# Scan conditions at other places, causal masks on the diagonal blocks after the scores, earlier sigmoids, and 8-bit rounding in three passes

## The diff under test

It differs from the kernel before in these points. Conditions are given to other steps: condition 0 of batch 1 is computed ahead of layer 0, condition 2 of batch 1 ahead of layer 1, and the last two steps of layer 0 and the last four of layer 1 have none; the layer inputs have three buffers instead of two. The first key projection goes to another bank, ahead of the query projection. The projections for batch 1 move from step 2 to steps 0 (query) and 1 (key). The masks are added behind the scores, on the two diagonal blocks of each head. The sigmoids of batches 0 and 1 come in step 13 of layer 0, with two table loads, and their conditions before the last residual. The 8-bit rounding takes three passes, with a second scaled copy made by ScalarE, and the residual behind it moves from GpSimd to VectorE. The first projections of layer 1 are issued before the last 8-bit product.

```diff
             r = 2 * b + u // 2
-            if L and r == 2 * B - 1:
-                return None
-            i, bb = (0, r + 1) if r < B - 1 else (1, r - B + 1) if r < 2 * B - 1 else (2, 0)
-            n = 1 + r + 2 * B * L
-            return i + 2 * L, bb, n, n % 2
+            n = (2, 2 * B + 2)[L] + r
+            i, bb = (((0, 2), (0, 3), (1, 0), (1, 1), (1, 2), (1, 3), (2, 0), None),
+                     ((2, 2), (2, 3), (3, 0), (3, 1), (3, 2), (3, 3), None, None))[L][r] or (None, None)
+            return None if i is None else (i, bb, n, n % 2)
         Q_MIN, DEN_SCALE = 2.0 ** -33, 2.0 ** -24
+        STEP8 = 2.0 ** -20
...
                .then_inc(sem("gmax_x"), 1)
-            for b in range(B):
-                eng.wait_ge(sem("y8_made"), b + 1)
-                eng.tensor_tensor(x[:, :, tok(b)], x[:, :, tok(b)], y8[:, :, tok(b)], ALU.add).then_inc(sem("x_res_8"), 1)
...
             inverse(0)
+            spread_decay(0, 1, 1, 1)
+            bonus_exp(0, 1, 1, 1)
...
                                              bias=bias, scale=vec[:, V_MASK + par:V_MASK + par + 1])
+                        if 2 * c + par < 2 * NC - 1:
+                            ins.then_inc(sem(f"q_part_{L}"), 1)
...
             def k_out(L, b):
+                src = OB if b == 0 else PJ
...
                     bias = vec[:, V_BK + c:V_BK + c + 1] if L == 0 else 0.0
-                    ins = eng.activation(k_sb[:, b % 2, c, :], PJ[:, c * T:(c + 1) * T], ACT.Identity, bias=bias)
+                    ins = eng.activation(k_sb[:, b % 2, c, :], src[:, c * T:(c + 1) * T], ACT.Identity, bias=bias)
...
             def attention(L):
+                k_out(L, 0)
                 q_out(L, 0)
-                k_out(L, 0)
+                inverse((1, 2 * B + 1)[L])
...
                             bonus_exp(i, bb, n, buf)
-                        if b == 0 and u == 2:
-                            q_out(L, 1)
...
                             inverse(n)
-                        if b == 0 and u == 2:
-                            k_out(L, 1)
-                        if 0 < b < B - 1 and u == 0:
+                        if b < B - 1 and u == 0:
                             q_out(L, b + 1)
-                        if 0 < b < B - 1 and u == 1:
+                        if b < B - 1 and u == 1:
...
                             v_out(L, b + 1)
+                        if L == 0 and b == B - 1 and u == 1:
+                            for done in range(B - 2):
+                                sigmoid_x(L, done)
+                            eng.preload_act_table_set("natural_log_exp_and_others")
...
                 if L == 0:
-                    for done in range(B - 1):
-                        sigmoid_x(L, done)
+                    sigmoid_x(L, B - 2)
...
             for b in range(B):
+                if b == 0:
+                    eng.wait_ge(sem("inv_low"), 1)
+                eng.activation(x_low[:, :, tok(b)], c_all[:, :, tok(b)], ACT.Copy, scale=inv_low[:, 0:1])
...
             eng.preload_act_table_set("natural_log_exp_and_others")
+            spread_decay(2, 1, 2 * B + 1, 1)
+            bonus_exp(2, 1, 2 * B + 1, 1)
...
         def _(eng):
-            def project(b, w, n_out):
+            def project(dst, b, w, n_out):
...
                     for k in range(NC):
-                        ins = eng.matmul(PJ[:, c * T:(c + 1) * T], w[:, k, c * P:(c + 1) * P], cst[:, b % 2, k, :],
+                        ins = eng.matmul(dst[:, c * T:(c + 1) * T], w[:, k, c * P:(c + 1) * P], cst[:, b % 3, k, :],
...
+            def input_of(L, b):
+                if L and b == 0:
+                    eng.wait_ge(sem("c_ready_1"), 1)
+                else:
+                    eng.wait_ge(sem("ratio_made"), b + 1 + 2 * B * L)
             def q_mm(L, b):
+                input_of(L, b)
+                if b:
+                    eng.wait_ge(sem(f"v_out_{L}"), b)
+                project(PJ, b, wq[L], f"q_mm_{L}")
+            def k_mm(L, b):
...
                     eng.wait_ge(sem(f"w{L}_in"), 64)
-                    if L:
-                        eng.wait_ge(sem("c_ready_1"), 1)
-                    else:
-                        eng.wait_ge(sem("ratio_made"), 1)
+                    input_of(L, b)
                 else:
-                    eng.wait_ge(sem("ratio_made"), b + 1 + 2 * B * L)
-                    eng.wait_ge(sem(f"v_out_{L}"), b)
-                project(b, wq[L], f"q_mm_{L}")
-            def k_mm(L, b):
-                eng.wait_ge(sem(f"q_out_{L}"), b + 1)
-                project(b, wk[L], f"k_mm_{L}")
+                    eng.wait_ge(sem(f"q_out_{L}"), b + 1)
+                project(OB if b == 0 else PJ, b, wk[L], f"k_mm_{L}")
             def v_mm(L, b):
-                eng.wait_ge(sem(f"k_out_{L}"), b + 1)
+                eng.wait_ge(sem(f"q_out_{L}" if b == 0 else f"k_out_{L}"), b + 1)
...
                     for k in range(NC):
-                        ins = eng.matmul(PJ[:, t * C:(t + 1) * C], cst[:, b % 2, k, t * P:(t + 1) * P], wv[L][:, k, :],
+                        ins = eng.matmul(PJ[:, t * C:(t + 1) * C], cst[:, b % 3, k, t * P:(t + 1) * P], wv[L][:, k, :],
...
+            def mask_diagonals(turned):
+                for i in range(HPT):
+                    for lo in (0, 2 * P):
+                        ins = eng.matmul(S[:, i, lo:lo + P], ident_b[:, :], causal_b[:, turned, :], start=False,
+                                         stop=lo > 0, skip_group_check=True)
+                return ins
...
                     eng.wait_ge(sem(f"k_out_{L}"), b + 1)
+                if v == 0:
+                    eng.wait_ge(sem(f"q_part_{L}"), 1)
+                if v == 1:
+                    eng.wait_ge(sem(f"q_out_{L}"), 1)
...
                     eng.wait_ge(sem(f"exp_{L}"), v - 1)
-                for i in range(HPT):
-                    eng.matmul(S[:, i, 0:3 * P], ident_b[:, :], causal_b[:, 0, :], start=True, stop=False)
...
                         rows = slice(i * SLOT, (i + 1) * SLOT)
-                        ins = eng.matmul(S[:, i, cols], q_sb[rows, b % 2, u, st * P:(st + 1) * P],
-                                         k_sb[rows, b % 2, u // 2, 0:P * (st + 1)], start=False, stop=st == 1)
-                ins.then_inc(sem(f"score_{L}"), 1)
+                        eng.matmul(S[:, i, cols], q_sb[rows, b % 2, u, st * P:(st + 1) * P],
+                                   k_sb[rows, b % 2, u // 2, 0:P * (st + 1)], start=st == 0, stop=False,
+                                   skip_group_check=True)
+                mask_diagonals(0).then_inc(sem(f"score_{L}"), 1)
...
                 eng.wait_ge(sem(f"neg_out_{L}"), v + 1)
-                for i in range(HPT):
-                    eng.matmul(S[:, i, 0:3 * P], ident_b[:, :], causal_b[:, 1, :], start=True, stop=False)
...
                         eng.matmul(S[:, i, cols], k_sb[rows, b % 2, u // 2, kt * P:(kt + 1) * P],
-                                   q_sb[rows, b % 2, u, q_cols], start=False, stop=False)
+                                   q_sb[rows, b % 2, u, q_cols], start=kt == 0, stop=False, skip_group_check=True)
...
                         rows = slice(i * SLOT, (i + 1) * SLOT)
-                        ins = eng.matmul(S[:, i, cols], pick[rows, :], neg_rows[rows, v % 2, q_cols], start=False,
-                                         stop=kt == 1)
-                ins.then_inc(sem(f"turned_score_{L}"), 1)
+                        eng.matmul(S[:, i, cols], pick[rows, :], neg_rows[rows, v % 2, q_cols], start=False, stop=False,
+                                   skip_group_check=True)
+                mask_diagonals(1).then_inc(sem(f"turned_score_{L}"), 1)
...
             def attention(L):
-                q_mm(L, 0)
-                k_mm(L, 0)
+                if L == 0:
+                    k_mm(0, 0)
+                    q_mm(0, 0)
...
                             pv(L, v - 1)
-                        if b == 0 and u == 2:
-                            q_mm(L, 1)
...
                             neg_mm(L, v + 1)
-                        if 0 < b < B - 1 and u == 0:
+                        if b < B - 1 and u == 0:
                             q_mm(L, b + 1)
-                        if 0 < b < B - 1 and u == 1 or b == 0 and u == 2:
+                        if b < B - 1 and u == 1:
...
             for b in range(B):
+                if b == B - 1:
+                    k_mm(1, 0)
+                    q_mm(1, 0)
...
                 eng.wait_ge(sem("num_made"), n + 1)
-                if b >= 2:
-                    eng.wait_ge(sem(f"v_mm_{L}"), b - 1)
-                eng.tensor_tensor(cst[:, b % 2, :, :], rden[:, 1, :, :], nd[:, 1, :, :], ALU.mult)\
+                if b >= 3:
+                    eng.wait_ge(sem(f"v_mm_{L}"), b - 2)
+                eng.tensor_tensor(cst[:, b % 3, :, :], rden[:, 1, :, :], nd[:, 1, :, :], ALU.mult)\
...
+            def condition_input(L, i, b, n, ngate, sigmoid, nsig):
+                buf = n % 2
```

(54 more changed lines are left out.)

## The computation

```python
def cond(r, k, v, w, u, temb):            # bidirectional decayed scan, run four times (conditions 0 to 3)
    tf = sigmoid(temb.sum(-1)); decay = exp(-exp(w)) * (0.5 + 0.5 * tf)
    ek = exp(min(k, 30)); ekv = ek * v
    nf, df = scan(ekv, ek); nb, db = scan(ekv, ek, reverse=True)   # a = a * decay + e
    euk = exp(min(u + k, 30))
    num, den = nf + nb - ekv + euk * v, df + db - ek + euk
    return sigmoid(r) * (num / max(den, 1e-8)) * (0.8 + 0.2 * tf)

x = x + attn0(cond0(x, side, side))       # causal attention, 16 heads of 16, fp32
x = x + fp8_linear(cond1(x, side, side))  # e4m3 values with one scale, bf16 result
x = x + attn1(cond2(x, side, side))
x = x + moe(cond3(x, side, side))         # 32 experts, top 6, shared expert
```

## Baseline

| | before |
|---|---|
| time, median of 3 runs | 677.1 us (676.58 to 678.62) |
| the profiled execution: time, span | 678.75 us, 676.9 us |
| mean granted clock of TensorE | 0.925 |
| busy TensorE matmul / VectorE / ScalarE / GpSimd | 523.4 / 432.0 / 275.4 / 211.8 us |
| VectorE busy, tenths, slices 1 to 20 of 40 (0 to 338 us) | 3748699999 8827799999 |
| chain that ended last: TensorE / VectorE / issue | 49% / 26% / 9% |
| the row maxima (line 1095) in the chain | 8% |

### Its profile

How to read it: one execution, slowest core, us unless ns; L and a number is a source line. 1 busy time by engine, 2 the same in 40 slices (tenths; PEclk the granted TensorE clock), 3 DMA queues, 4 the chain that set the end, 5 groups by cost and what they waited for, 6 DMA issues and landing times.

```text
span 676.9 us, 12242 instructions
## 1 busy us (share of the span) xinstructions
PE 523.4 (77%) x4564; PEld 407.6 (60%) x4564; DVE 432.0 (64%) x834; ACT 275.4 (41%) x557; POOL 211.8 (31%) x169
## 2 busy tenths in 40 slices
PE   0278799998716779999875689169999999999950
PEld 0156566665404456666654355059999999999940
DVE  3748699999882779999936833036566566566510
ACT  3323464654533445454534111024444444444420
POOL 2000000000012000000000577705778777687772
PEclk9999799999966999999996599679999999999995
DMA  7999910000000000000003233275997869769423
GB/s 279 267 219 223 227 47 1 2 2 1 1 1 0 1 2 1 2 1 2 2 1 135 91 116 110 98 225 143 220 216 197 221 163 228 210 174 225 108 23 68
DMA packets 56716, 71.97 MB, mean 106 GB/s; under 512 B 11777, under 2 KB 45036, under 8 KB 56544
## 3 DMA queue, kind: packets, MB, share of 16 engines
q1 hardware_dynamic: 40272, 57.48, 30.2%
q0 software_dynamic: 16400, 13.87, 11.1%
HBM read 42.22 MB, written 37.04 MB: 117 GB/s over the span
## 4 chain that ended last, share of the span: by engine, by line
PE 49%; DVE 26%; issue 9%; POOL 7%; ACT 5%; DMA 2%; POOLq 0%; SPq 0%; DVEq 0%
PE S L894 14%; DVE negmax L1095 8%; PE PJ L907 8%; POOL xe_rows L358 6%; PE OB L907 4%; PE TB L879 3%; PE S L692 3%; PE S L706 2%; DVE both L979 2%; PE PJ L676 2%; PE S L702 2%; PE PJ L638 2%; DVE fwd L967 2%; PE S L688 2%; PE S L710 2%
## 5 line engine op out<-in xcount | busy, mean ns | idle before, releaser
L894 PE MATMUL S<-xgT,wgu_s 128*128 128x384 f32 x576 | 108.6, 341 | 1.2 <-DVE hidden_f L1336 1.2
L358 POOL DMA_INDIRECT xe_rows<-x_tok,slot_i x48 | 47.2, 984 | 182.5 <-ACT x_tok L577 168.1
L894 PEld LDWEIGHTS S<-xgT,wgu_s 128*128 128x128 f32 x576 | 99.3, 189 | 1.5 <-issue 1.4
L369 POOL DMA_INDIRECT out<-sig,y_token x48 | 75.9, 1581 | 46.6 <-ACT sig L612 33.9
L1095 DVE TENSOR_REDUCE negmax<-S 128x4 f32<-128x512 f32 x64 | 58.3, 952 | 46.0 <-PE S L692 34.1
L369 POOL DMA_INDIRECT odd_out<-sig,y_token x48 | 76.6, 1595 | 24.4 <-ACT sig L612 12.3
L445 ACT ACTIVATE prob<-S 128x1536 f32<-128x1536 f32 x32 | 46.4, 1449 | 66.1 <-PE S L710 66.1
L907 PE MATMUL PJ<-x8m,hidden_f 128*128 128x256 f32 x256 | 60.5, 379 | 1.4 <-ACT sig L612 1.4
L1333 DVE TENSOR_TENSOR hidden_f<-ek,S 128x384 f32<-128x384 f32 x32 | 17.7, 554 | 56.9 <-ACT ek L595 56.9
L907 PEld LDWEIGHTS PJ<-x8m,hidden_f 128*128 128x128 f32 x256 | 47.9, 190 | 6.7 <-issue 1.8
L346 POOL PARTITION_ALL_REDUCE amax_x<-amax_x x1 | 0.4, 380 | 162.2 <-DVE amax_x L1085 162.2
(11 more groups left out here) (178 smaller groups left out, 1018.0 us busy)
## 6 DMA issues: line engine op xcount, KB each, us to landing
xe_rows<-x8m SPq DMA_DIRECT2D x4, 3468.0 KB, 41.9
ratio<-xe_rows SPq DMA_DIRECT2D x32, 433.5 KB, 4.1
ek<-in_wgu SPq DMA_DIRECT2D x32, 384.0 KB, 4.6
x8m<-in_wd SPq DMA_DIRECT2D x32, 256.0 KB, 2.9
x<-in_x SPq DMA_DIRECT2D x1, 1024.0 KB, 7.3
odd_out<-x8m SPq DMA_DIRECT2D x1, 1024.0 KB, 29.3
out<-side SPq DMA_DIRECT2D x8, 128.0 KB, 5.5
out<-odd_out POOLq DMA_DIRECT2D x1, 1024.0 KB, 7.9
```

The lines of the kernel that those rows point to most:

```text
L358: eng.indirect_dma_start(xe_rows, bass.IndirectOffsetOnAxis(slot_i[:, t, k:k + 1], 0), x_tok[:, t, :], None, bounds_check=ROWS - 1, oob_is ...
L369: eng.indirect_dma_start((out, odd_out)[j % 2], bass.IndirectOffsetOnAxis(y_token[:, j, t:t + 1], 0), ye_sb[:, j % 2, t, :], None, bounds_ ...
L894: ins = eng.matmul(S[:, m, 0:CAP], fast(wgu_s[:, j % 2, a, k, m * P:(m + 1) * P]), fast(xgT[:, j % 2, b, k, :]), start=n == 0, stop=n == N ...
```

## Expected

Both attention layers were taken as bound by one serial loop between TensorE and VectorE per group of four heads. Terms 8 + 8 + 1 + 1 = 18 us off 677.1 gave about 659 us, between 649 and 668.

## Measured

Run time went down by 1.6%.

| | before | changed kernel |
|---|---|---|
| time, median of 4 runs | 677.86 us (676.58 to 679.84) | 667.2 us (663.91 to 670.84) |
| ratio, 95% interval | | 0.9844 (0.9806 to 0.9881) |
| the profiled execution: time, span | 678.75 us, 676.9 us | 670.84 us, 668.9 us |
| mean granted clock of TensorE | 0.925 | 0.910 |

What follows compares the result with a forecast made beforehand.

Steps and rivals of the forecast that it cites:

- Masks: Both attention layers, each step: diagonal blocks of 8 x 128 instead of 4 x 384 save 0.4 us a step, counted as 8 us.
- Batch 1's projections in separate steps: Long step of each layer, 13.6 and 11.8 us, falls to about 8 us; less 1 us a layer elsewhere, 8 us gained.
- the condition ahead of a layer fits into VectorE's idle time: Ahead of each layer: moved conditions, about 10 us, fit VectorE's idle 11.62 and 11.98 us; layer 0's first maximum stays near 42.
- Between the layers: Layer 0 to layer 1: +4 us for later maximum, less 3 for early sigmoids and conditions, 2 for rounding: -1 us.
- Lighter last steps: Last steps of both layers: lighter work gives 1 us more.
- The way to the other side: VectorE already sets the step, masks give nothing, conditions cost 10 us twice against 16 us gained: 681 us; slower 0.03.

## Looking back

### Why the prediction was right in the whole and wrong in two of its terms

The forecast was 659 us, between 649 and 668; the kernel takes 667.2 us instead of 677.86. Direction and range held, the gain was 10.7 us and not 18. The main cause of the measured gain is the mask: with the diagonal masks alone put into the old kernel it took 669.25 us (8.5 us less, ratio 0.9876), while the new order of work with the old masks took 676.9 us (0.9 us less, ratio 0.9982, an interval that contains 1).

- **Masks, 8 us forecast: right in size, less so in place.** Alone they gave 8.5 us, with an interval from about 5 to 12. The reason held: an ordinary step, whose chain of waits ran through TensorE and both masks, fell from 8.17 to 7.70 us and then met VectorE's own work. With seven of every eight mask products left out as well, the step with the second half of a condition stayed at 7.70 us and the other fell only to 7.33 us, although TensorE had nearly 1 us less to do in each. But only ten of the thirty steps are such ordinary ones, and the steps of the profiled execution with the masks alone account for 5.7 us. The rest lies outside of them, and part of it in TensorE work that the masks leave alone, so that the total came so close to 8 us is partly luck. (The forecast's 0.4 us over 30 steps are 12 us and not 13; this number enters no sum.)
- **Batch 1's projections in separate steps, 8 us forecast after 1 us a layer for the steps that take them over: mis-sized.** The forecast's own figures, the two long steps of 13.6 and 11.8 us brought down to 8 us each and 2 us taken off again, make 7.4 us and not 8. The long steps fell by more than expected, 13.66 to 7.33 and 11.76 to 7.32 us, 10.8 us together. But the first two steps of the layers grew by 1.9 and 4.4 us, not by 1 us each. Net this gave 4.5 us.
- **What failed there is the sentence that the condition ahead of a layer fits into VectorE's idle time.** In layer 0 it does, on VectorE: the first maximum came at 41.9 us, as forecast. But the products ahead of it now end earlier and TensorE waits some 5 us for VectorE, in both layers. After that wait the granted clock of TensorE was 0.64 and 0.69 in the first two steps of layer 0, where the kernel before had 1.00 and 0.80, and 0.50 and 0.63 in those of layer 1, where it had 1.00 and 1.00; 1.00 is 2.4 GHz and 0.50 is 1.2 GHz. In layer 1's second step the same turned scores took 1.24 us instead of 0.71. With eight unused products that keep TensorE busy there, layer 0's clock stayed at 1.00 and its first two steps took 12.6 instead of 15.4 us. So in layer 0 the wait is shown to be the cause; in layer 1 the same products cut the wait from 5.10 to 1.98 us and did not hold the clock, and what lowers it there is open. Beside it stands another wait of TensorE, of 6.17 us, ahead of layer 1's first scores.
- **Between the layers, -1 us forecast, +3.3 us measured.** Split at the rounding: up to it only 1.4 us were gained (3 forecast), partly because the last output projection took 3.06 us instead of 1.99. The rounding gave 2.1 us (2 forecast: 9.7 us instead of 11.8); no run took it alone. Behind it 6.8 us were lost (4 forecast), and there VectorE's work on the condition, from 203.67 to about 214 us, lay whole on the chain of waits. The forecast named the cause, the last 8-bit product behind two projections, and sized it too small: the first of them took 3.75 us at a granted clock of 0.51, the second 1.76 us at 1.00. With that product issued first, the stretch was 2.7 us shorter.
- **Lighter last steps, 1 us forecast: right in size.** The steps before the last one fell from 7.55 and 7.68 to 7.08 and 7.09 us in layer 1, and from 7.55 and 7.69 to 7.32 and 7.69 in layer 0. About 0.5 us of that comes from the masks, which alone gave 7.32 and 7.33 us where 7.55 stood. Not forecast: the seventh step of each layer fell from 8.55 to 7.71 us, because it no longer makes a layer input; with the masks alone it stayed at 8.56.
- **The way to the other side did not come:** VectorE setting the step already, and both conditions ahead of the layers whole on the path, 681 us. VectorE did not set an ordinary step before; it had 0.4 to 0.8 us idle in one. The condition ahead of a layer did not lie whole on the path of layer 0, but it did in layer 1. (The 681 us of this rival still counted 16 us of gain; without the masks' 8 the forecast's own terms leave 10.)

The two halves are nearly additive: 8.5 us for the masks alone and 0.9 us for the new order alone make 9.4 us, beside 10.7 us for both; the difference is small against the 7 us over which the runs of the changed kernel spread. The forecast gave the new order 10 us of its 18; that is where it was too high.

One term of the rounding shows a port. In the timeline of the kernel before, GpSimd's residual overlaps VectorE's passes:

```profile
200.55 0.69 DVE L1127 TENSOR_TENSOR c_all<-c_all,x8m 128x512 f32<-128x512 f32 x1
...
201.16 2.71 POOL L350 TENSOR_TENSOR x<-x,y 128x512 f32<-128x512 f32 x2 [7.46 <-issue]
201.28 1.57 DVE L1129 TENSOR_TENSOR x<-c_all,x8m 128x512 bf16<-128x512 f32 x1
```

The last pass takes 0.69 us without GpSimd and 1.57 us beside it; with the residual on VectorE every pass of two inputs takes 0.69 us. Two more passes beside GpSimd took 1.37 us instead of 0.42 and 1.53 us instead of 0.69; together with the first that is 2.7 us of the 11.8. The Trainium skill, page "SBUF — State Buffer", section "SBUF: two separate sides", says that VectorE and GpSimd share one pair of ports as an exclusive lock, held for a whole instruction, also where a VectorE instruction with two inputs in SBUF meets a GpSimd instruction that reads SBUF. This trace agrees: the pass that met GpSimd's addition was 0.88 us longer.

### What to carry to other kernels

Where two engines take turns in a loop, find the work of the second before making the first cheaper: here the cheaper masks were worth 0.47 us a step, and leaving out nearly 1 us more of TensorE's work gave 0.37 us in one step of two and nothing in the other, since VectorE had only 0.29 us idle left in the one and none in the other. Work that is moved into an engine's idle time can still cost: if another engine now waits for it, look at that engine's granted clock behind the wait, and at what was queued ahead of the one instruction the moved work needs. And measure the halves of a mixed change alone; here the masks carried nearly all of the gain.

### What the runs showed of the hardware that was not expected

- Eight bf16 products of 128 columns, with the same weights loaded anew each time, took 0.55 to 0.57 us in the chain; four of 384 columns took 0.65 to 0.82 us. Per column the small ones cost as much or more: 0.54 to 0.56 ns over their 1024 columns, against 0.42 to 0.53 ns over the 1536 of the others.
- The granted clock after a wait of TensorE did not behave alike in the two layers: with the wait cut to 1.83 us in layer 0 it stayed at 1.00, with the wait cut to 1.98 us in layer 1 it was 0.73 and then 0.64. In layer 1 TensorE had already stood 6.17 us, and the clock had been 0.55 and then 0.63 up to 207.6 us, 5.6 us before the first product behind the second wait.
- The two additional table loads of ScalarE at the end of layer 0 cost no time there. The step in which the first lies took 7.69 us, as with the diagonal masks alone and without the loads. The second lies behind the last maxima, and the next exponential began 4.05 us after these, again as without the loads. A load takes 1.28 us. The Trainium skill, page "ScalarE: Activation LUTs", section "What ACT_TABLE_LOAD costs", gives about 1283 ns for the load, which the trace shares, and about 1380 ns of drain with it, which the trace does not show: an activation ended at 160.68 us, the load began at 160.70, and the next activation began at 162.00.
